# Two of eight token groups computed densely for all 64 experts, six sorted and sent in two chunks instead of four

## Chip, cores and metric

One NeuronCore of a Trainium2 chip runs the whole program. The metric is device microseconds of one execution. Below, PE is TensorE, DVE VectorE, ACT ScalarE, POOL GpSimd and SP the engine that issues most DMAs.

## What is computed

A decoder of two layers on x (32 sequences of 128 tokens, 128 channels, float32): attention, wide cross attention and a quantised feed-forward; then attention, cross attention and a mixture of experts. Only the last part is touched:

```python
shared = silu(x @ sg_w.T) * (x @ su_w.T) @ sd_w.T
scores = sigmoid(x @ gate_w.T) + gate_bias
...                                   # 4 of 8 expert groups, then 6 of 64 experts
topk_w, topk_i = lax.top_k(masked_scores, K)
comb = zeros((T, E)).at[arange(T)[:, None], topk_i].add(topk_w / (topk_w.sum(-1) + 1e-08))
h = silu(einsum('th,eih->eti', x, eg_w)) * einsum('th,eih->eti', x, eu_w)
routed = einsum('eti,ehi,te->th', h, ed_w, comb)
return shared + routed                # added to x by the layer
```

T is 4096 tokens, E is 64 experts, K is 6, the inner width of an expert is 64.

## The kernel before

The tokens are 32 blocks of 128 (one sequence each), in eight groups of four. Each engine has its own program, written out in order by hand; semaphores join them, so an instruction that waits holds all that stand behind it on its engine. All weights of the experts lie in SBUF.

*Routing* of a group (`route`, 16 steps on DVE): normalised tokens are transposed and multiplied by the gate on PE (`transpose_inputs`, `logits`), ACT makes scores, DVE picks the six experts and their weights `w`. `ranks` on PE and `rank` on DVE give each chosen pair its place among its expert's tokens; `starts`, `list_tiles`, `table` and `slots` give the row numbers of a whole chunk.

*Sending.* For each block and each of its six choices POOL issues one indirect DMA, which scatters the 128 tokens into the rows of `slots_in` in DRAM (L2481). Each expert's rows are filled up to whole tiles of 128.

*Rounds.* A round loads eight such tiles (SP, 512 KB), transposes them (L1986), multiplies each by its expert's gate and up weights (L2000), applies silu (ACT) and the product (DVE), transposes (L2007), multiplies by the down weights (L2016) and stores to `slots_out`.

*Gathers and combines.* POOL issues six indirect DMAs per block that gather the rows back (L2493), into a ring of four buffers; DVE adds them, weighted, to x (`combine`, L2346). A chunk's gathers wait for all of that chunk's stores.

`SPANS` cuts the groups into chunks (0), (1 to 3), (4 to 6), (7). A chunk needs as many rounds as its tiles can at worst be: 11, 17, 17 and 11, 56 in all. Group 0 is routed within cross attention (`tail`). The shared expert follows behind the last round, one group at a time, from transposes made anew. POOL's program here is: all scatters, then all gathers.

Of the kernel before, what the change touches and what calls it, by code (L numbers as in the profile page):

```python
# [1862 lines left out]
SPANS = (0, 1), (1, 4), (4, 7), (7, 8)  # L1863
# [15 lines left out]
LAST_OF = [FIRST_OF[chunk] + rounds_of(chunk) - 1 for chunk in range(len(SPANS))]  # L1879


def chunk_of(g):

    return [chunk for chunk, (first, end) in enumerate(SPANS) if first <= g < end][0]


class ExpertSemaphores:

    def __init__(self, sem, stage):
# [7 lines left out]
        self.logits = sem(f"{stage}_logits")  # L1897
        self.scores = sem(f"{stage}_scores")
        self.ranked = sem(f"{stage}_ranked")
        self.placed = sem(f"{stage}_placed")  # L1900
        self.listed = sem(f"{stage}_listed")
        self.tabled = sem(f"{stage}_tabled")
        self.tables = sem(f"{stage}_tables")
# [16 lines left out]
        self.shared_t = sem(f"{stage}_shared_t")  # L1920
        self.shared_s = sem(f"{stage}_shared_s")
        self.shared_in = sem(f"{stage}_shared_in")
        self.shared_silus = sem(f"{stage}_shared_silus")
        self.shared_products = sem(f"{stage}_shared_products")
        self.shared_out = sem(f"{stage}_shared_out")
        self.shared_added = sem(f"{stage}_shared_added")
# [3 lines left out]
AHEAD = 3  # L1930


def moe_tensor(pe, nc, m, s):

    due = {"scores": 0, "placed": 0, "tables": 0}
    experts = {}

    def misc_read():

        wait(pe, s.scores, due["scores"])  # L1940
        wait(pe, s.placed, due["placed"])
        wait(pe, s.tables, due["tables"])
# [8 lines left out]
    def logits(g):  # L1951
        pe.wait_ge(s.x_f, g + 1)
        for q in range(GB):
            last = nc.tensor.matmul(m.misc[:, q * E:q * E + E], m.xf[:, q * 128:q * 128 + 128],
                                    m.gate_w[:], start=True, stop=True)
        last.then_inc(s.logits, 1)
        due["scores"] = g + 1

    def ranks(g):
        misc_read()  # L1960
        pe.wait_ge(m.s.route, ROUTE_STEPS * g + ROUTE_STEPS - 1)
        if g == 0:
            pe.wait_ge(s.tables_in, m.tables_loads)
# [8 lines left out]
        due["placed"] = g + 1  # L1972

    def table(chunk):
        misc_read()
        pe.wait_ge(s.listed, chunk + 1)
# [3 lines left out]
        due["tables"] = chunk + 1  # L1980

    def tiles_in(n):
        pe.wait_ge(s.tile_in[n % XBUFS], 16 * (n // XBUFS) + 16)
        for k in range(2):
# [4 lines left out]
    def gate_up(n):  # L1989
        chunk, r = ROUNDS[n]  # L1990
        if r == 0:
            pe.wait_ge(s.tables, chunk + 1)
# [17 lines left out]
    def down(n):  # L2010
        pe.wait_ge(s.hidden_s, 2 * n + 2)
        wait(pe, s.low_tiles, n)
# [8 lines left out]
    def body(n):  # L2021
        chunk, r = ROUNDS[n]
        if r == 0:
            tiles_in(n)
        gate_up(n)
        between(n)
# [5 lines left out]
        after(n)  # L2032
        if n == LAST_OF[chunk]:
            down(n)

    def between(n):
        if n in (AHEAD + 2, AHEAD + 4, AHEAD + 6):
            ranks(3 + (n - AHEAD) // 2)

    def after(n):  # L2040
        if n == 1:
            transpose_inputs(4)
        elif n == 2:
            logits(4)
        elif n in (AHEAD, AHEAD + 2, AHEAD + 4):
            transpose_inputs(5 + (n - AHEAD) // 2)
        elif n in (AHEAD + 1, AHEAD + 3, AHEAD + 5):
            logits(5 + (n - AHEAD) // 2)

    def shared_tokens(g):  # L2050
        for q in range(GB):
            last = nc.tensor.transpose(m.turn[0][:, q * 128:q * 128 + 128], m.xh[:, GB * g + q, :], m.ident[:])
        last.then_inc(s.shared_t, 1)

    def shared_gate_up(g):
        pe.wait_ge(s.shared_s, g + 1)
        wait(pe, s.shared_products, g)
        for k in range(2):
            last = nc.tensor.matmul(m.bank[k][:], m.shw[:, k, :], m.xt8[:, 0:512], start=True, stop=True)
        last.then_inc(s.shared_in, 1)  # L2060

    def shared_down(g):
        pe.wait_ge(s.shared_products, g + 1)
        wait(pe, s.shared_added, g)
        for q in range(GB):
            last = nc.tensor.matmul(m.out_bank[0][:, q * 128:q * 128 + 128], m.h[:, g % 2, q * 128:q * 128 + 128],
                                    m.shw[:, 2, :], start=True, stop=True)
        last.then_inc(s.shared_out, 1)

    def tail(b, c):  # L2070
        if (b, c) == (27, 0):
            transpose_inputs(0)
        if (b, c) == (28, 0):
            logits(0)
        if (b, c) == (31, 1):
            ranks(0)

    def run():
        transpose_inputs(1)
        logits(1)  # L2080
        table(0)
        transpose_inputs(2)
        logits(2)
        ranks(1)
        transpose_inputs(3)
        logits(3)
        ranks(2)
        ranks(3)
        table(1)
        pe.wait_ge(s.weights_in, m.expert_loads)  # L2090
        for n in range(NR):
            if n == FIRST_OF[1]:
                table(2)
                ranks(7)
                table(3)
            body(n)
        shared_tokens(0)
        wait(pe, s.low_tiles, NR)
        for g in range(G):
            shared_gate_up(g)  # L2100
            if g + 1 < G:
                shared_tokens(g + 1)
            if g > 0:
                shared_down(g - 1)
        shared_down(G - 1)
# [4 lines left out]
def moe_scalar(act, nc, m, s):  # L2110

    def copy_inputs(g):
        act.wait_ge(s.x_t, g + 1)
        nc.scalar.copy(m.xf[:], m.misc[:]).then_inc(s.x_f, 1)

    def routing_scores(g):
        act.wait_ge(s.logits, g + 1)
        act.wait_ge(m.s.route, ROUTE_STEPS * (g - 1) + 1)
# [1209 lines left out]
```

## Time and profile before

| | |
|---|---|
| median of three runs | 2000.07 us (1996.82 to 2004.47) |
| profiled execution, span | 2000.6 us; its own time is taken as this span |
| busy, PE / DVE / ACT / POOL | 1713.8 / 1342.0 / 1223.9 / 942.7 us |
| MoE part, after cross attention | about 1490 to 2000.6 us |

In the rows further down, times are microseconds from the start of the span; a row gives the start and length of a group of instructions on one engine, what it writes and reads, and in brackets the idle time ahead of it with what ended it. A float32 matmul leaves two records (two passes), a transpose one.

### The profile page before, as it was taken

Reading aid. Unit: us, or ns where it says so; the run is one execution under the profiler, and the core shown is the slowest. Engines: PE = TensorE matmul, PEld = TensorE weight load, DVE = VectorE, ACT = ScalarE, POOL = GpSimd, SP = SyncE. Lnnn points to the kernel's source line nnn. Section 1 sums busy time; section 2 is a strip of 40 time slices with the busy share of each in tenths; the row PEclk is TensorE's granted clock in tenths of the full one; section 3 lists DMA queues with packets and bytes.
Section 4 is the critical chain, followed back from the end, with each engine's and each line's share of the span. In section 5 each row is a group of like instructions: output and inputs, shape, how many; then the busy total and the mean of one; then the engine's idle time right before and its main releaser. Section 6 shows DMA issues by size and latency. Waiting matters only on the chain.

```text
span 2000.6 us, 46446 instructions
## 1 busy us (share of the span) xinstructions
PE 1713.8 (86%) x15613; PEld 1436.5 (72%) x15613; DVE 1342.0 (67%) x3995; ACT 1223.9 (61%) x2893; POOL 942.7 (47%) x1220
## 2 busy tenths in 40 slices
PE   6999999999999999998328999999974759896863
PEld 4877778888888888875127787878753759895842
DVE  4667767777766666656887778766678576475543
ACT  3666567776777777765873666787742636563520
POOL 2555544444444444430002655522107777777776
PEclk7999999999999999999759999999976989998986
DMA  6533497000000000000003344456613537675632
GB/s 180 170 113 114 131 348 237 2 2 2 2 2 2 2 2 2 2 1 1 0 0 111 100 123 130 118 152 184 176 30 107 184 134 269 214 259 180 200 110 73
DMA packets 156593, 208.47 MB, mean 104 GB/s; under 512 B 19069, under 2 KB 125757, under 8 KB 156221
## 3 DMA queue, kind: packets, MB, share of 16 engines
q1 hardware_dynamic: 137916, 175.54, 28.2%
q0 software_dynamic: 12288, 25.19, 4.1%
q10 hardware_dynamic: 6160, 4.78, 0.7%
q8 instruction: 134, 2.20, 0.5%
q14 instruction: 95, 0.77, 0.1%
HBM read 96.74 MB, written 108.95 MB: 103 GB/s over the span
## 4 chain that ended last, share of the span: by engine, by line
PE 65%; POOL 9%; DVE 9%; issue 6%; ACT 4%; SPq 3%; DMA 3%; ACTq 0%; POOLq 0%; DVEq 0%
POOL yk L2493 7%; PE bank L1000 6%; PE score_banks L285 6%; PE bank L1016 6%; PE score_banks L989 5%; PE bank L941 5%; PE bank L942 4%; PE bank L943 4%; PE bank L296 4%; PE score_banks L2000 3%; PE score_banks L267 3%; PE bank L1986 2%; SPq L202 2%; PE score_banks L266 1%; PE score_banks L2016 1%
## 5 line engine op out<-in xcount | busy, mean ns | idle before, releaser
L1439 POOL TENSOR_TENSOR pw<-ew,rw 128x410 f32<-128x410 f32 x256 | 222.5, 869 | 369.3 <-DVE rw L1289 369.3
L465 ACT ACTIVATE pt<-score_banks 128x512 f32<-128x512 f32 (+1 forms) x384 | 229.7, 600 | 115.6 <-PE score_banks L285 115.0
L1153 ACT ACTIVATE ew<-score_banks,nmax 128x205 f32<-128x205 f32 x512 | 217.4, 434 | 103.2 <-DVE nmax L1282 101.9
L579 DVE TENSOR_REDUCE nmx<-score_banks 128x4 fp32r<-128x512 f32 (+1 forms) x288 | 171.6, 596 | 123.1 <-PE score_banks L267 120.1
L731 POOL TENSOR_SCALAR_AFFINE_SELECT pt<-pt 128x512 f32<-128x512 f32 x256 | 164.6, 644 | 167.1 <-ACT pt L465 167.0
L285 PE MATMUL score_banks<-q_pack,k_diag 128*128 128x128 f32 (+1 forms) x1536 | 238.4, 279 | 0.4
L2481 POOL DMA_INDIRECT slots_in<-xh,idx x192 | 189.7, 988 | 88.5 <-issue 57.6
L285 PEld LDWEIGHTS score_banks<-q_pack,k_diag 128*128 128x128 f32 (+1 forms) x1536 | 189.8, 181 | 46.3 <-issue 37.1
L2493 POOL DMA_INDIRECT yk<-slots_out,idx x192 | 183.5, 956 | 58.5 <-issue 57.6
L267 PE MATMUL score_banks<-k_diag,q_pack 96*128 96x512 f32 (+1 forms) x384 | 187.9, 491 | 1.2 <-DVE nmx L575 0.7
L1162 ACT COPY pwt<-bank 128x512 f32<-128x512 f32 x256 | 150.1, 586 | 46.9 <-PE bank L1000 46.9
L1000 PE MATMUL bank<-ident,pw 128*128 128x128 f32 (+1 forms) x1024 | 159.1, 278 | 9.1 <-ACT pwt L1162 4.6
L1000 PEld LDWEIGHTS bank<-ident,pw 128*128 128x128 f32 (+1 forms) x1024 | 114.1, 144 | 59.4 <-issue 47.7
L296 PE MATMUL bank<-pt,vx 128*32 128x128 f32 (+1 forms) x3072 | 146.9, 284 | 3.4 <-POOL pt L731 2.2
L1282 DVE TENSOR_REDUCE nmax<-score_banks 128x2 f32<-128x410 f32 x256 | 135.7, 572 | 0.0
L1016 PE MATMUL bank<-pwt,vs 128*64 128x128 f32 (+1 forms) x2048 | 126.7, 275 | 0.0
L2000 PE MATMUL score_banks<-experts,xt 128*128 x896 | 117.2, 286 | 6.0 <-issue 5.9
L2346 DVE SCALAR_TENSOR_TENSOR x<-yk,wk,x 128x128 f32<-128x128 f32 x192 | 67.7, 353 | 79.2 <-DMA yk<-slots_out,idx 49.3
L1016 PEld LDWEIGHTS bank<-pwt,vs 128*64 128x64 f32 (+1 forms) x2048 | 112.1, 136 | 10.4 <-issue 10.4
L2000 PEld LDWEIGHTS score_banks<-experts,xt 128*128 128x128 f32 x896 | 109.7, 200 | 12.1 <-issue 11.9
L575 DVE CUSTOM_DVE_ANT_0 masked<-score_banks,causal 128x128 bf16<-128x128 f32 x384 | 87.9, 286 | 42.1 <-PE score_banks L267 42.0
L296 PEld LDWEIGHTS bank<-pt,vx 128*32 128x32 f32 (+1 forms) x3072 | 91.1, 111 | 24.2 <-issue 13.2
(396 smaller groups left out, 4375.3 us busy)
## 6 DMA issues: line engine op xcount, KB each, us to landing
xr<-slots_in SPq DMA_DIRECT2D x56, 512.0 KB
slots_out<-yr SPq DMA_DIRECT2D x56, 512.0 KB, 3.1
slots_in<-zero SPq DMA_DIRECT2D x2, 8704.0 KB, 51.2
q_rows<-q_hi SPq DMA_DIRECT2D x96, 128.0 KB, 2.9
q_pack<-q_rows SPq DMA_DIRECT2D x32, 384.0 KB
slots_in<-zero SPq DMA_DIRECT2D x2, 5632.0 KB, 33.5
experts<-in_experts SPq DMA_DIRECT2D x25, 320.0 KB, 3.8
q_rows<-q_lo SPq DMA_DIRECT2D x48, 128.0 KB, 3.0
```

What stands on the lines that cost most here:

```text
L267: nc.tensor.matmul(bank.rearrange("p (h k) -> p h k", h=HC), a.queries(b, c)[0:DATA], a.keys_of_heads(b, c)[0:DATA], start=not mask_first, ...
L285: last = nc.tensor.matmul(bank[0:a.keys, 128 * h:128 * h + 128], a.keys_of_head(b, c, h), a.queries(b, c), start=True, stop=True)
L296: last = nc.tensor.matmul(m.mixed[ROWS * h:ROWS * h + ROWS, 128 * c:128 * c + 128], m.vx[0:a.keys, u % 2, HC * c + h, :], m.pt[0:a.keys, c ...
L465: nc.scalar.activation(m.pt[0:a.keys, c, :, :].rearrange("p h t -> p (h t)"), m.flip[c % 2][0:a.keys, :], ACT.Exp).then_inc(s.exped.semaph ...
L579: nc.vector.tensor_reduce(m.nmx[:, b % 2, :, 0, c], m.score[c % 2][:, 0:HC * a.columns].rearrange("p (h k) -> p h k", h=HC)[:, :, 0:a.keys ...
L1000: last = nc.tensor.transpose(m.turned[0:rows, at:at + 128], m.pw[:, n, h, 128 * part:128 * part + rows], m.ident[:])
L1016: last = nc.tensor.matmul(m.mix[XD * h:XD * h + XD, at:at + 128], m.vs[0:rows, half, k, part, head:head + XD], m.pwt[0:rows, n, probs:prob ...
L1153: last = nc.scalar.activation(m.ew[:, n % 2, h, :], score_bank(m, n, h), ACT.Exp, bias=m.nmax[:, n // 2, 2 * (n % 2) + h:2 * (n % 2) + h + 1],
L1439: nc.gpsimd.tensor_tensor(m.pw[:, n, :, :], m.ew[:, n % 2, :, :], m.rw[:, n % 2, :].unsqueeze(2).broadcast_to([128, 2, KW]), ALU.mult)\
L2000: last = nc.tensor.matmul(m.both[:, j // 4, j % 4, :, :], m.xt8[:, 128 * j:128 * j + 128], m.gate_up[:, :, bass.ds(experts[n][j], F)], sta ...
L2481: nc.gpsimd.indirect_dma_start(out=m.slots_in[chunk_of(g)], out_offset=bass.IndirectOffsetOnAxis(ap=m.idx[:, at:at + 1], axis=0), in_=m.xh ...
L2493: nc.gpsimd.indirect_dma_start(out=m.yk[:, b % GBUFS, k, :], out_offset=None, in_=m.slots_out[chunk], in_offset=bass.IndirectOffsetOnAxis( ...
```

## The change

`SPANS` becomes (1, 4), (4, 7): groups 1 to 6 are sorted and sent as before, in two chunks of 17 rounds, 34 in all. Groups 0 and 7 are computed for every expert. A *unit* is one block of 128 tokens with eight of the 64 experts: PE multiplies the block's kept transposed input by 512 columns of gate weights and 512 of up weights, ACT applies silu, DVE the product, POOL (units 0 to 9) or DVE (the others) multiplies each expert's hidden part by that token's weight for it (zero for most), PE transposes, ACT copies, and PE adds up the down products of all 64 experts in two PSUM banks over eight units. The down matmuls use 64 rows of the array each, from partitions 0 to 63 or 64 to 127 in turn. Units 0 to 31 (group 0), then 32 to 39 (the shared expert, one per group, from the inputs `xf` that are now kept) stand ahead of the rounds, units 40 to 71 (group 7) behind them. The routing of groups 1 to 6 is spread between the units, and the combines between rounds and late units.

```diff
-SPANS = (0, 1), (1, 4), (4, 7), (7, 8)
+SPANS = (1, 4), (4, 7)
+DENSE = (0, 7)
...
+    def unit_in(k):
+        wait(pe, s.unit_products, k - 1)
...
+            nc.tensor.matmul(gates, tokens, m.gate_up[:, 0, columns], start=True, stop=True)
+            nc.tensor.matmul(ups, tokens, m.gate_up[:, 1, columns], start=True, stop=True).then_inc(s.unit_in, 1)
...
+    def unit_turn(k):
+        s.wait_shared(pe, k)
+        wait(pe, s.unit_hidden, dense_before(k))
+        for p in range(4):
+            last = nc.tensor.transpose(m.bank[2][:, 128 * p:128 * p + 128], m.h[:, k % 2, 128 * p:128 * p + 128], m.ident[:])
...
+    def unit_out(k):
...
+            for p in range(4):
+                for half in range(2):
+                    rows, e = slice(F * half, F * half + F), BLOCK_UNITS * n + 2 * p + half
+                    out = m.out_bank[half][:, 128 * q:128 * q + 128].rearrange("p (a c) -> p a c", a=2)
+                    last = nc.tensor.matmul(out, turned_hidden(m, k)[rows, 128 * p:128 * p + 128],
+                                            m.down[rows, :, F * e:F * e + F], start=n == 0 and p == 0,
+                                            stop=n == BLOCK_UNITS - 1 and p == 3)
...
+        for k in range(first + 1, end + 1):
+            if k < end:
+                unit_in(k)
...
+            if is_dense(k - 1):
+                unit_turn(k - 1)
+            if first == 0:
+                routing(k - 1)
+            if k > first + 1:
+                unit_out(k - 2)
...
+    def unit_add(k):
+
+        dve.wait_ge(s.unit_out, k + 1)
...
+        for r in range(5 * k, min(5 * k + 5, ROUTE_STEPS * EARLY_ROUTES)):
+            if r in (ROUTE_STEPS + 7, 2 * ROUTE_STEPS + 7):
+                rank(r // ROUTE_STEPS)
+            route(1 + r // ROUTE_STEPS, r % ROUTE_STEPS)
+        if k == 10:
+            rank(3)
+            starts(0)
+            slots(1)
...
+        for r in range(3 * (k - 15), 3 * (k - 15) + 3):
...
+                route(4 + r // ROUTE_STEPS, r % ROUTE_STEPS)
+        if k == 33:
+            rank(6)
+            starts(1)
+            slots(4)
...
+        for n in range(ROUND_COMBINES, len(SPARSE)):
+            if k == min(BEFORE_ROUNDS + max(0, (5 * (n - 12) + 12) // 2), UNITS + 1):
+                combine(SPARSE[n])
...
+        for k in range(ROUND_COMBINES):
+            if n == FIRST_OF[1] + 3 + (3 * k + 1) // 2:
+                combine(SPARSE[k])
```

POOL's whole program behind cross attention, as one piece of the difference (`slots_in` and `slots_out` are the DRAM buffers, `w_early` the weights of groups 0 and 1):

```order
 L724 COPY vx<-v_store 77x16x8 x7
-L2481 DMA slots_in<-xh,idx 11264x128 x24
-L2481 DMA slots_in<-xh,idx 17408x128 x144
-L2481 DMA slots_in<-xh,idx 11264x128 x24
-L2493 DMA yk<-slots_out,idx 128x128 x192
-L3041 UNCONDITIONAL_BRANCH
+L2678 TENSOR_TENSOR h<-h,w_early 128x512 x10
+L2686 DMA slots_in<-xh,idx 17408x128 x144
+L2698 DMA yk<-slots_out,idx 128x128 x144
```

Ten multiplications now stand ahead of the first scatter, and 96 of the 384 indirect DMAs are gone.

DVE behind the last update of x by cross attention, before: the places of group 0 (`carry`, `sv`), the starts of its chunk (`n`, `ends`, `off`), and then its tile list and slots.

```order
L601 BN_STATS stats<-x 128x6
L2209 TENSOR_SCALAR xh<-x,rstd,shift 128x128 x4
L2283 COPY carry<-bank 128x64
L2284 SCALAR_TENSOR_TENSOR sv<-bank,selb 128x256
L2294 TENSOR_SCALAR n<-carry 128x64
L2295 TENSOR_SCALAR n<-n 128x64
L2296 TENSOR_SCALAR n<-n 128x64
L2297 SCALAR_TENSOR_TENSOR ends<-fresh_e,n 128x64
L2298 TENSOR_TENSOR off<-ends,n 128x64
```

And now, at the same place: the product of unit 0 (L2503), five steps of group 1's routing, the product of unit 1.

```order
L601 BN_STATS stats<-x 128x6
L2503 TENSOR_TENSOR h<-score_banks,xt 128x512
L2368 TENSOR_TENSOR sc<-sg,gate_b 128x256
L2371 TENSOR_REDUCE gs<-sc 128x32
L2374 MEMSET tmp 128x1
L2376 MAX g<-gs 128x8 x4
L2379 TENSOR_TENSOR ga<-gs,g 128x32
L2380 TENSOR_TENSOR ge<-gs,g 128x32
L2382 TENSOR_REDUCE na<-ga 128x4
L2383 SCALAR_TENSOR_TENSOR gp<-fresh_g,ge 128x32
L2503 TENSOR_TENSOR h<-bank,xt 128x512
```

The row numbers of the first chunk now come behind unit 10's product, and the routing waits for the first unit's product.

PE behind cross attention's last matmul (L314), before: the inputs and logits of group 1, the table of the first chunk, and the inputs and logits of group 2.

```order
L314 MATMUL bank<-w4o,ot 128x128
L1948 MATMUL bank<-ident,xh 128x128 x4
L1954 MATMUL bank<-gate_w,xf 128x64 x4
L1978 MATMUL bank<-ident,etab 1x128 x2
L1948 MATMUL bank<-ident,xh 128x128 x4
L1954 MATMUL bank<-gate_w,xf 128x64 x4
```

And now: the inputs of units 0 and 1 (L2049, L2050) stand between the inputs and the logits of groups 2 and 3, and unit 0's transposes (L2060) behind them.

```order
L314 MATMUL bank<-w4o,ot 128x128
L2006 MATMUL bank<-ident,xh 128x128 x4
L2049 MATMUL score_banks<-experts,xf 128x512
L2050 MATMUL score_banks<-experts,xf 128x512
L2012 MATMUL bank<-gate_w,yr 128x64 x4
L2006 MATMUL bank<-ident,xh 128x128 x4
L2049 MATMUL bank<-experts,xf 128x512
L2050 MATMUL bank<-experts,xf 128x512
L2012 MATMUL bank<-gate_w,yr 128x64 x4
L2060 MATMUL score_banks<-ident,h 128x128 x4
```

Group 1's inputs and logits have moved into cross attention, and the logits of groups 2 and 3 stand each behind a unit's input.

## Rows read from the trace of the kernel before

**Rows 1.** The page: two of its groups (busy us, mean ns, idle before)

```profile
L1439 POOL TENSOR_TENSOR pw<-ew,rw 128x410 f32<-128x410 f32 x256 | 222.5, 869 | 369.3 <-DVE rw L1289 369.3
...
L2346 DVE SCALAR_TENSOR_TENSOR x<-yk,wk,x 128x128 f32<-128x128 f32 x192 | 67.7, 353 | 79.2 <-DMA yk<-slots_out,idx 49.3
```

**Rows 2.** Busy us of PE, PEld, DVE, ACT, POOL by stretch; granted clock, DMA

```profile
1491.00:1530.00 39.00, 13.45 (x85) 10.51 (x86) 35.51 (x151) 2.90 (x6) 24.98 (x24) 0.50 0.12 40
1640.00:1720.00 80.00, 79.26 (x712) 78.80 (x712) 46.80 (x79) 53.11 (x97) 61.30 (x62) 1.00 0.71 241
```

**Rows 3.** Scatters, gathers by line: ns min/median/max, first, last start; idle us, times

```profile
L2481 POOL DMA_INDIRECT slots_in<-xh,idx x192: 954/958/1815, 1497.3 to 1749.5; - x192
...
  issue: 57.6, 189
  DVE idx L2328: 30.9, 3
...
L2493 POOL DMA_INDIRECT yk<-slots_out,idx x192: 940/944/1253, 1750.8 to 1991.5; - x192
```

**Rows 4.** Timeline of DVE: the last update of x by cross attention

```profile
1489.40 0.29 DVE L596 TENSOR_TENSOR x<-bank,x 128x128 f32<-128x128 f32 x1 [1.82 <-PE bank L314]
```

**Rows 5.** Timeline of the end: the last combine

```profile
1994.07 2.29 DVE L2346 SCALAR_TENSOR_TENSOR x<-yk,wk,x 128x128 f32<-128x128 f32 x6 [5.18 <-DMA yk<-slots_out,idx]
```

**Rows 6.** Timeline of PE: one round of the steady stretch

```profile
1663.67 1.95 PE L2000 MATMUL score_banks<-experts,xt 128*128 x16
...
1666.33 1.06 PE L2016 MATMUL score_banks<-experts,ht 128*128 x8
...
1668.12 0.60 PE L2007 MATMUL score_banks<-ident,h 128*128 128x128 f32 x4
1668.55 1.95 PE L2000 MATMUL score_banks<-experts,xt 128*128 x16
```

**Rows 7.** First transposes of chunks 1 (the chain) and 2 (timeline of PE)

```profile
1637.64 1.90 PE bank L1986 x8
...
1731.33 0.90 PE L1986 MATMUL bank<-ident,xr 128*128 128x128 f32 x3 [6.36 <-DMA xr<-slots_in]
```

**Rows 8.** The chain: float32 matmuls of 512 columns in the feed-forward

```profile
927.71 2.58 PE score_banks L1816 x6
```

**Rows 9.** Timeline of PE: 64-row matmuls of the wide attention, and what follows

```profile
575.60 1.66 PE L989 MATMUL score_banks<-ks,qs 64*128 64x205 f32 x16
577.19 0.38 PE L941 MATMUL bank<-kvt_hi,wide_hi 128*128 128x256 f32 x1
577.41 0.28 PE L942 MATMUL bank<-kvt_lo,wide_hi 128*128 128x256 f32 x1
577.53 0.28 PE L943 MATMUL bank<-kvt_hi,wide_lo 128*128 128x256 f32 x1
```

**Rows 10.** Timeline: group 1's transposes and scores, a table load, a silu, a multiplication

```profile
1491.90 1.09 PE L1948 MATMUL bank<-ident,xh 128*128 128x128 f32 x4 [2.54 <-DVE sv L2284]
...
1495.67 0.38 ACT L2119 ACTIVATE sg<-bank 128x256 f32<-128x256 f32 x1 [2.06 <-PE bank L1954]
...
1485.80 1.28 ACT L2187 ACT_TABLE_LOAD   x1
...
1665.66 0.60 ACT L2127 ACTIVATE sl<-score_banks 128x512 f32<-128x512 f32 x1 [0.60 <-PE score_banks L2000]
...
1668.93 0.55 DVE L2336 TENSOR_TENSOR eq<-sv,val 128x384 f32<-128x384 f32 x1
```

**Rows 11.** Timeline of DVE: slots of group 0, and the routing of group 1

```profile
1493.91 0.42 DVE L2316 SCALAR_TENSOR_TENSOR sq<-sv,off 128x256 f32<-128x256 f32 x1
...
1496.27 0.18 DVE L2328 TENSOR_TENSOR idx<-idx,iv 128x24 int32<-128x24 int32 x1
...
1499.86 0.40 DVE L2224 TENSOR_TENSOR sc<-sg,gate_b 128x256 f32<-128x256 f32 x1
...
1507.86 0.43 DVE L2224 TENSOR_TENSOR sc<-sg,gate_b 128x256 f32<-128x256 f32 x1
```

More of the change, by code:

```diff
@@ L1979, in table @@
         last.then_inc(s.tabled, 1)
-        due["tables"] = chunk + 1
+        due["tables"] = 2 * chunk + 2
+    def unit_in(k):
+        wait(pe, s.unit_products, k - 1)
+        if k == 1:
+            wait(pe, cross.updated, B)
+        gates, ups = m.unit_banks[k % 2]
+        if is_dense(k):
+            g, q, n = place_of(k)
+            tokens, columns = m.xf[g][:, 128 * q:128 * q + 128], slice(512 * n, 512 * n + 512)
+            nc.tensor.matmul(gates, tokens, m.gate_up[:, 0, columns], start=True, stop=True)
+            nc.tensor.matmul(ups, tokens, m.gate_up[:, 1, columns], start=True, stop=True).then_inc(s.unit_in, 1)
+        else:
+            tokens = m.xf[k - SHARED_FROM]
+            nc.tensor.matmul(gates, m.shw[:, 0, :], tokens, start=True, stop=True)
+            nc.tensor.matmul(ups, m.shw[:, 1, :], tokens, start=True, stop=True).then_inc(s.unit_in, 1)
@@ L2022, in body @@
         chunk, r = ROUNDS[n]
-        if r == 0:
+        if r == 0 and n > 0:
             tiles_in(n)
         gate_up(n)
-        between(n)
         if n < LAST_OF[chunk]:
@@ L2031, in body @@
         turn_hidden(n)
-        after(n)
+        if n == NR - 1:
+            pe.wait_ge(s.tiles_s, 2 * NR)
+            unit_in(BEFORE_ROUNDS)
         if n == LAST_OF[chunk]:
             down(n)
[L2036 to L2068, printed above, removed]
     def tail(b, c):
@@ L2183, in tail, with routing, units @@
             first_exponentials()
+        if (b, c) == (29, 3):
+            copy_inputs(1)
     def gap(n):
         if n == 0:
[L2187 to L2192 removed]
+            second_scores()
+        if n == 1:
+            act.wait_ge(m.s.stats, 2 * B + 1)
+            normalise(2)
+            normalise(3)
+    def routing(k):
+        if k in (2, 3):
+            normalise(k + 2)
+        if k in (5, 8):
+            copy_inputs(4 + (k - 5) // 3)
+        if k in (6, 9):
+            keep_logits(4 + (k - 6) // 3)
+        if k == 9:
+            pair_scores(4)
+        if k == 16:
+            act.wait_ge(m.s.stats, 2 * B + 2)
+        if k in (16, 17):
+            normalise(k - 10)
+        if k in (18, 20):
+            copy_inputs(6 + (k - 18) // 2)
+        if k in (19, 21):
+            keep_logits(6 + (k - 19) // 2)
+        if k == 21:
+            pair_scores(6)
+    def units(first, end):
+        for k in range(first, end + 1):
+            if k < end:
+                unit_silu(k)
+            if k > first and is_dense(k - 1):
+                unit_hidden(k - 1)
+            if first == 0:
+                routing(k)
+    def run():
+        copy_inputs(2)
+        keep_logits(2)
+        copy_inputs(3)
+        keep_logits(3)
+        pair_scores(2)
+        units(0, BEFORE_ROUNDS)
         for n in range(NR):
             body(n)
[L2195 to L2199 removed]
+        units(BEFORE_ROUNDS, UNITS)
     return tail, gap, run
@@ L2750, in program @@
         m.causal = sb("causal", [128, HC * T], BF16)
+        with ExitStack() as part:
+            over = placer(part)
+            m.xf6 = over("xf6", [128, 512])
         m.xn = sb("xn", [128, 2, C])
@@ L2871, in program @@
         m.wdn = sb("wdn", [128, FI])
+        with ExitStack() as part:
+            over = placer(part)
+            m.sgs_b = over("sgs_b", [128, 2, GB * E])
         m.ys = sb("ys", [128, NC * T])
```

469 lines of the change are left out of this document (292 added, 177 removed).

## Prediction

> **What bounds the kernel now.** All of the change lies behind the end of cross attention, whose last update of x is at 1489.40 [rows 4], so only the last 510 us count. I read that part engine by engine: the table of stages, then the lines of the stage's busiest engines, then single rounds. In the table, TensorE (PE) is full in the steady rounds, 79.26 of 80 us, but has 13.45 of 39 ahead of them; GpSimd (POOL) is busy 25 of those 39 and 61 of those 80 [rows 2]. The row counts of the two indirect-DMA lines say what that is: 192 scatters and 192 gathers, each about 0.95 us with 57.6/189 = 0.30 us of issue behind it, the first at 1497.3 and the last at 1991.5 [rows 3]. That is 384 x 1.26 = 484 us in a stretch of 495: POOL does nothing else, and nearly never pauses. Its waits for slot numbers from VectorE (DVE), 30.9 us over three, are mostly the one ahead of the first. So POOL bounds the mixture-of-experts (MoE) part from its first scatter to its last gather; ahead of it lie 8 us, and behind it 9: landing, the last combine to 1996.36 [rows 5], the store.
>
> **What goes.** Groups 0 and 7 no longer travel: 2 x 4 x 6 = 48 scatters and 48 gathers, 96 x 1.26 = 121 us of POOL. Rounds fall from 56 to 34: 22 x 4.88 us of TensorE (two starts of the same line at 1663.67 and 1668.55 [rows 6]) = 107 us. Two of the three chunk boundaries go, each with a TensorE pause like the 6.36 us at 1731.33 [rows 7]. The old shared expert at the end goes too; it lay under the gathers and gives nothing by itself.
>
> **What comes: the unit.** 64 dense units and 8 shared ones. A dense unit is, on TensorE, two matmuls of 512 columns, four transposes, and eight matmuls of 64 rows by 128 columns.
> - 512 columns: six records take 2.58 us, two records to a matmul, so 0.86 us each at the full clock [rows 8]; two are 1.72.
> - Four transposes: from 1668.12 to 1668.55, 0.44 [rows 6].
> - Eight matmuls of 64 rows: at 128 rows eight take 1.79 (1666.33 to 1668.12 [rows 6]). The wide attention has 64-row matmuls that alternate between the two halves of the array and two banks, as the new ones do: 16 records of 205 columns in 1.59 us, 0.099 each [rows 9]. Alone, 205 columns would cost 0.43 x 205/512 = 0.172. So pairs run at 0.58 of the price, and 16 records of 128 columns come to 0.58 x 1.79 = 1.03. Bounds: 0.9 if pairs overlap entirely, 1.79 if not at all; I take 1.03, since that row has the same form.
> - Change of form: behind the 64-row matmuls the next one takes 0.22 to its successor where 0.12 is usual [rows 9]: 0.1 once per unit.
>
> Sum 3.3 us per dense unit. By the Trainium skill, "TensorEngine Tiling (Array Packing)", Key Properties, a change of tiling mode drains the engine, which speaks against this change: two changes per unit. The trace agrees at 0.1 us; at a drain on both sides the unit would be 3.4 and the sum 5 us longer.
>
> A shared unit is 1.72 + 4 x 0.22 = 2.6. ScalarE (ACT) has two 512-wide operations in a unit, 0.6 each [rows 10], and DVE a product and a share, each about 0.7 by the 384-wide row of 0.55 [rows 10]: both lie under 3.3. What hides their chain: between the input of unit k and its transposes TensorE has the output of k-2 and the input of k+1, 2.75 us, against 0.8 + 0.8 + 0.7 = 2.3 for silu, product and share. That holds while DVE is free.
>
> **The path, in clock times of the profiled execution (span 2000.6, which is also the median of the runs, 2000.07).**
> A. *First product of a unit: 1504.5.* ACT does the logits of groups 2 and 3 before the first silu, and DVE's routing now stands behind the first product. Before, one group's transposes to its scores took 1491.90 to 1496.05, 4.15 us, at a granted clock of 0.50, the 1.2 GHz level [rows 2, 10]. Two groups 8.3; two unit inputs between them, half beside ACT's copies, 3; pair sigmoid 0.6, table load 1.28, silu 0.6, product 0.7. Sum 14.5 behind 1489.7, so 1504.5 rounded. DVE idles through it.
> B. *First scatter: 1550 instead of 1497.35.* It needs the routing of groups 1 to 3, cut in pieces of five steps between units 0 to 9. DVE's work: 3 x 8.0 us of routing (1499.86 to 1507.86 [rows 11]), three ranks of 1.0 and the starts 1.3 (estimates: three and five instructions, 0.42 for 256 columns and half of it for 64, by [rows 11]), one slots of 2.5 (1493.91 to 1496.45 [rows 11]), ten products 7, one share and one add 1.4: 39. Each rank on DVE waits for its matmuls on TensorE, which now stand behind a unit's share and transposes: 1.0 + 0.4 and the matmuls, less what DVE does meanwhile, 2 us each, 6. Both ends: 0 if DVE always finds them done, 12 at twice that. Sum 45. POOL multiplies the shares of these ten units, 1.0 us each by its 128x410 row of 869 ns [rows 1], beside DVE; done by DVE they would cost it 7 more.
> The Trainium skill, "SBUF — State Buffer", Who interferes with whom, says that a DVE instruction with two SBUF inputs contends with a GpSimd one that reads SBUF; the route steps have two. By that the ten units could lose a share each, 10 us, and end at 1965. No row before shows such a pair.
> C. *First round: 1657.* Units 11 to 14 carry slots, tile list and norm on DVE: 0.7 + 0.7 + 2.5 = 3.9 twice, and an estimated 8.5 for the norm's some 30 small instructions. Units 15 to 31 are TensorE's, 17 x 3.3 = 56, with 4 for the transposes, logits and ranks between them. Units 32 to 39 are DVE's again: 1.5 each for product, mark and add, 12; rank with its wait, starts, three slots, the tile list and two tables, two memsets and four steps of group 7, 16; and 3 where TensorE's 2.6 is longer. Sum 31. 1550 + 16 + 60 + 31 = 1657. The scatters of the first chunk end at 1550 + 91, land and are loaded by 1648: not the limit.
> D. *First round of the second chunk: 1754.* Before, 17 rounds with their boundary took 1637.64 to 1731.33, 93.7 [rows 7]. I add 3 for the rest of group 7's routing, which stands ahead of the first round's product on DVE. The second chunk's scatters end by 1732.
> E. *Second chunk to the second late unit: 88.5*, 1842: the 93.7 less the pause of 6.36 [rows 7], and 1.2 because that unit waits for the copies of the last round's output. The eight combines in these rounds wait for gathers that arrive 7.5 us apart; they stand 7.3 apart, 8 us behind. Hidden; without this cover they cost as before, 49.3 us over the 32 blocks, 1.5 each [rows 1].
> F. *Thirty late units: 99*, 1941. The second chunk's 72 gathers run 1842 to 1932 beside them.
> G. *Tail: 14*: last unit's input to its output 6.4, adds 0.7, last combine 2.3, store 4.2 (from the combine's end to the span's, as before [rows 5]).
> **Sum: 1955 us, 2.25% less.** POOL's gain of 121 is cut by a start 53 us later and by waits for TensorE at its two chunk ends. TensorE sets the end, which it did not before.
>
> **Rivals.**
> 1. *Quicker, 1925:* the three waits of B do not occur and A takes 11, so the first scatter is at 1540, and front units keep pace so that the scatters set the rounds: 1540 + 98 = 1638, second chunk 1733, late units at 3.0. For it: 1.72 + 0.44 + 0.9 is 3.06, and the steady rounds show TensorE 79.26 of 80 us busy [rows 2], so such loops do run without gaps. Against: DVE has 39 us of work in B whatever the rest does, and in-order ranks.
> 2. *Pairs do not overlap, 2000 or no change:* the eight matmuls at 1.79, unit 4.1; 0.8 x (17 + 30 + about 10) = 46 on top. For it: the new matmuls stream 128 columns where the row of [rows 9] streams 205, with equally many weight loads. Against: the weight loads there were no limit.
> 3. *Slower, 2040:* the unit loop is bound by its own chain and not by TensorE. It is 1.72 + 0.8 + 0.8 + 0.7 + 0.5 + 0.8 + 1.03 = 6.4 us end to end; if DVE, which waits in order for unit outputs, takes away half the overlap, a unit is 4.8, and 1.5 x 57 = 85 us come on top. It decides at 4.1 us per unit, where the gain of 45 is gone. For it: DVE stood idle behind gathers in the second chunk before, 49.3 us [rows 1], an in-order wait of the same kind. Against: the cover of 2.75 us over 2.3.
>
> **How the numbers follow.** Forecast (1928 to 1990) 0.68; rival 1 0.15; rival 2 0.09; rival 3 0.08. Half a per cent, 10 us, is about what a measurement can tell (the three runs spread over 7.6 us). Faster needs under 1990: 0.68 + 0.15 = 0.83, and a little of rival 2: 0.84. Same 0.08, slower 0.08. Below, the range takes in rival 1 with 10 us to spare for its unknown waits, 1915; above, the bound of unpaired matmuls in the late units alone, 1955 + 30 x 0.8 = 1979, with the 13 us by which A to C may be short: 1992. Outside are perhaps 0.04 below and 0.14 above.
>
> **What the changed profile would show.** First indirect DMA near 1550; a dense unit every 3.3 us in the late stretch, with the 64-row line at about 1.0 us per eight; rounds at 4.88; the first round near 1657, held by TensorE or DVE rather than by the load; the second chunk near 1754; a last gather near 1935, ahead of the last unit. A first scatter behind 1565, units beyond 4.1 us, or combines that wait for gathers in the late units would make the forecast wrong.

## The result and the profile after

The changed kernel takes 1977.2 us (median of four runs, 1973.04 to 1989.24) beside 2002.27 for the kernel before: ratio 0.9892, 95% interval 0.9856 to 0.9928. That is 1.1% faster where 2.25% was forecast. The profiled execution spans 1976.3 us, 21.3 more than the 1955 of the sum.

The steps of the sum can be read off one by one. First GpSimd's two lines, which answer to [rows 3]:

```profile
L2686 POOL DMA_INDIRECT slots_in<-xh,idx x144: 954/958/1618, 1554.9 to 1741.5; - x144
...
L2698 POOL DMA_INDIRECT yk<-slots_out,idx x144: 940/944/1413, 1761.3 to 1954.2; - x144
...
  DMA slots_out<-yr: 18.9, 1
  DVE x L2494: 11.0, 5
```

GpSimd no longer sets the end: it waits 18.9 us for the first chunk's last store and 11.0 for VectorE to free a buffer. The first scatter comes at 1554.9 instead of 1550, and the last gather is issued 22 us ahead of the end. The next rows are TensorE's timeline of one steady dense unit, from its input's first matmul at 1871.64 to the next one's at 1875.08 (of the 64-row matmuls one record of the first, the second and the last pair stands here):

```profile
1871.64 1.12 PE L2049 MATMUL score_banks<-experts,xf 128*128 128x512 f32 x2
1872.60 1.02 PE L2050 MATMUL score_banks<-experts,xf 128*128 128x512 f32 x2
1873.46 0.60 PE L2060 MATMUL score_banks<-ident,h 128*128 128x128 f32 x4
1873.99 0.37 PE L2073 MATMUL score_banks<-experts,xr 64*128 64x128 f32 x1
1874.20 0.27 PE L2073 MATMUL score_banks<-experts,xr 64*128 64x128 f32 x1
...
1874.87 0.27 PE L2073 MATMUL score_banks<-experts,xr 64*128 64x128 f32 x1
1875.08 1.13 PE L2049 MATMUL bank<-experts,xf 128*128 128x512 f32 x2
```

A unit is 3.44 us, without any idle time. The pairs start 0.11 us apart (0.67 us for the six steps from 1874.20 to 1874.87), as single records of 128 columns do, so eight 64-row matmuls take 0.88: the two of a pair overlap entirely. But 0.1 is lost at each of four places: from the last transpose to the first pair (0.53 where four transposes take 0.44 in [rows 6]), from the first pair to the second (0.21), behind the last pair (0.20 to the next input), and at that input's first matmul (0.96 to the next, where 0.86 is usual). 1.72 + 0.44 + 0.88 + 0.4 = 3.44.

The same timeline at the joints between units and rounds, first the first round, then the chunk boundary, then the first late units:

```profile
1664.89 2.00 PE L2103 MATMUL score_banks<-experts,xt 128*128 x16
...
1673.24 1.11 PE L2110 MATMUL score_banks<-ident,h 128*128 128x128 f32 x4 [5.48 <-DVE h L2608]
1674.15 3.72 PE L2103 MATMUL score_banks<-experts,xt 128*128 x16
...
1680.81 1.95 PE L2103 MATMUL score_banks<-experts,xt 128*128 x16
...
1749.73 1.95 PE L2103 MATMUL score_banks<-experts,xt 128*128 x16
...
1764.06 1.33 PE L2089 MATMUL bank<-ident,xr 128*128 128x128 f32 x5 [6.75 <-DMA xr<-slots_in]
...
1766.04 3.78 PE L2103 MATMUL score_banks<-experts,xt 128*128 x16
...
1857.76 1.10 PE L2049 MATMUL bank<-experts,xf 128*128 128x512 f32 x2 [0.83 <-issue]
...
1864.95 0.67 PE L2060 MATMUL score_banks<-ident,h 128*128 128x128 f32 x4 [3.08 <-DVE h L2513]
1867.56 1.76 PE L2049 MATMUL bank<-experts,xf 128*128 128x512 f32 x2
```

Behind each of the first two waits a round's sixteen records take 3.7 to 3.8 us instead of 1.95. Stretches of the granted clock (the number behind POOL's busy time) show why:

```profile
1672.00:1678.00 6.00, 4.76 (x23) 4.61 (x24) 2.73 (x6) 1.25 (x3) 4.48 (x6) 0.52 0.14 46
1678.00:1683.00 5.00, 5.00 (x47) 5.00 (x46) 2.96 (x5) 3.43 (x7) 3.78 (x5) 1.00 0.33 122
1764.00:1770.00 6.00, 5.93 (x27) 5.54 (x28) 0.00 (x0) 1.33 (x3) 4.58 (x5) 0.51 0.59 210
```

Behind the idle 5.5 and 6.8 us TensorE is granted about half of full speed, the 1.2 GHz level, and 2.4 GHz again from 1678 on. Each of these two pauses costs its own length and 1.2 to 1.8 us of the next round.

What VectorE does at these joints: ahead of the first round's product it finishes group 7's routing, and at the first late unit it has twelve combine instructions in a row, with the next unit's product behind them:

```profile
1672.16 0.42 DVE L2419 TENSOR_TENSOR w_late<-sc,selb 128x256 f32<-128x256 f32 x1
1672.51 0.68 DVE L2608 TENSOR_TENSOR h<-score_banks,sl 128x512 f32<-128x512 f32 x1
...
1858.90 4.67 DVE L2494 SCALAR_TENSOR_TENSOR x<-yk,wk,x 128x128 f32<-128x128 f32 x12
1863.49 0.68 DVE L2503 TENSOR_TENSOR h<-bank,xr 128x512 f32<-128x512 f32 x1
```

And the first units, GpSimd beside VectorE:

```profile
1501.70 1.15 POOL L2678 TENSOR_TENSOR h<-h,w_early 128x512 f32<-128x512 f32 x1 [28.54 <-DVE h L2503]
1501.98 0.42 DVE L2371 TENSOR_REDUCE gs<-sc 128x32 f32<-128x256 f32 x1
...
1508.59 0.42 DVE L2402 TENSOR_TENSOR sa<-ms,m 128x256 f32<-128x256 f32 x1
1508.75 1.15 POOL L2678 TENSOR_TENSOR h<-h,w_early 128x512 f32<-128x512 f32 x1 [3.56 <-DVE h L2503]
1508.92 1.26 DVE L2403 TENSOR_TENSOR se<-ms,m 128x256 f32<-128x256 f32 x1
```

The reduction with one input keeps its 0.42 us beside the share; the comparison with two inputs, 0.42 us elsewhere, takes 1.26 and ends 0.28 us behind the share. Beside eight of GpSimd's ten shares one routing instruction with two inputs is so lengthened, by 0.42 to 0.85 us: 5.8 us in sum.

### The profile page after: what moved, and what is told of

Read it like the earlier page. It is cut to its first block, busy times and chain, and to the rows that moved or that the text cites. A ratio compares the mean times of both kernels' runs of the same rounds, so it can differ in the third digit from the quotient of the medians.

```text
span 1976.3 us, 47055 instructions
## 1 busy us (share of the span) xinstructions
PE 1788.3 (90%) x16052; PEld 1441.5 (73%) x16113; DVE 1354.5 (69%) x3951; ACT 1222.0 (62%) x2903; POOL 865.3 (44%) x1134
## 4 chain that ended last, share of the span: by engine, by line
PE 76%; DVE 10%; ACT 4%; issue 4%; SPq 2%; DMA 2%; POOL 1%; ACTq 0%; DVEq 0%; POOLq 0%
PE score_banks L285 7%; PE bank L1000 6%; PE bank L1016 6%; PE score_banks L989 5%; PE bank L941 5%; PE bank L942 4%; PE bank L943 4%; PE bank L296 4%; PE score_banks L267 4%; PE score_banks L2103 3%; PE score_banks L2073 3%; PE bank L305 2%; PE score_banks L1816 1%; PE score_banks L2121 1%; PE bank L2121 1%
## 5 line engine op out<-in xcount | busy, mean ns | idle before, releaser
L2698 POOL DMA_INDIRECT yk<-slots_out,idx x144 | 140.7, 977 | 71.9 <-issue 42.0
L2686 POOL DMA_INDIRECT slots_in<-xh,idx x144 | 144.0, 1000 | 58.2 <-issue 43.6
L1016 PEld LDWEIGHTS bank<-pwt,vs 128*64 128x64 f32 (+1 forms) x2048 | 112.0, 136 | 10.4 <-issue 10.4
L989 PE MATMUL score_banks<-ks,qs 64*128 64x205 f32 x1024 | 106.9, 346 | 1.2 <-ACT ew L1153 1.2
L1153 ACT ACTIVATION_READ_ACCUMULATOR ew<-score_banks,nmax 128x1 f32 x512 | 104.5, 204 | 0.0
L458 ACT CAST q_pack<-bank 32x512 fp32r<-32x512 f32 x96 | 55.5, 579 | 69.5 <-PE bank L274 69.4
```

The source lines that it names most:

```text
L989: last = nc.tensor.matmul(score_bank(m, n, h), m.qs[rows, n // 2, n % 2, :], m.ks[rows, n // 2, n % 2, 0:KW], start=True, stop=True)
L1016: last = nc.tensor.matmul(m.mix[XD * h:XD * h + XD, at:at + 128], m.vs[0:rows, half, k, part, head:head + XD], m.pwt[0:rows, n, probs:prob ...
L1153: last = nc.scalar.activation(m.ew[:, n % 2, h, :], score_bank(m, n, h), ACT.Exp, bias=m.nmax[:, n // 2, 2 * (n % 2) + h:2 * (n % 2) + h + 1],
```

## The experiments

The theory: the three parts that the sum had too small are a unit's change of tiling form, GpSimd's shares beside VectorE's routing, and VectorE's work at the joints. The rival to each stands in its expectation. The MoE part begins at another time in each run (the first unit's first matmul at 1489.4 in the changed kernel, 1481.6 to 1491.7 in the others), so stretches are counted from that matmul on; from there to the end the changed kernel takes 486.9 us. All are edits of the changed kernel; runs 9 and 10 repeat 5 and 8.

**1. Shares on VectorE.**

```diff
-POOL_UNITS = 10
+POOL_UNITS = 0
```

> All of a dense unit's share multiplications on VectorE; GpSimd does none. Theory (a GpSimd share holds back VectorE's instructions with two SBUF inputs, 4.6 us in sum over the first ten units): VectorE gets ten shares of 0.69 us, 6.9, and loses none of its steps any more, so the first scatter comes at 1555 to 1557.5, within 2.5 us of 1554.9, no routing step on VectorE is above 0.7 us, and the time is within 3 us of the changed kernel's. Rival (the two engines do not disturb each other, the long records are something else): VectorE only gets work, the first scatter comes 7 us later, near 1562, the long records stay, and the time grows by 5 to 7 us.

Measured: ratio 0.9867 (0.9836 to 0.9898), median 1973.36. Its scatter line:

```profile
L2686 POOL DMA_INDIRECT slots_in<-xh,idx x144: 954/958/1621, 1549.3 to 1735.5; - x144
```

From the first unit's matmul at 1486.0 that is 63.3 us, 2.2 less than the 65.5 before the edit, although VectorE has 6.9 us more to do. No routing instruction is above 0.69 any more. From the first product the scatter comes after 52.2 us instead of 54.0. Busy times in these two stretches, of the changed kernel and of run 1 (VectorE's is the third):

```profile
1500.92:1554.91 53.99, 45.61 (x314) 28.60 (x314) 42.25 (x137) 20.36 (x38) 11.08 (x10) 0.91 0.00 1
...
1497.09:1549.28 52.19, 45.18 (x314) 28.46 (x314) 43.27 (x147) 20.33 (x38) 0.00 (x1) 0.91 0.00 1
```

Without the ten shares VectorE's work is 43.27 - 6.9 = 36.4 us; beside GpSimd it is 42.25, 5.9 more, which the eight lengthened instructions account for. The rest is waiting, 11.7 against 8.9 us, and that varies by itself: runs 5 and 9, one kernel, need 53.6 and 51.4 us for this stretch. So the shares cost 5.9 us beside GpSimd and 6.9 on VectorE; the theory holds, and the rival's 7 us of delay do not occur. The 2.2 us themselves, and the 1.6 us to the end, are within what the runs can tell.

**2. Down projections with 128 rows.** The lower half of the down weights is stored one expert further, so that one slice holds experts 2p and 2p + 1 above each other; the rounds read it at two offsets.

```diff
-                for half in range(2):
-                    rows, e = slice(F * half, F * half + F), BLOCK_UNITS * n + 2 * p + half
...
-                    last = nc.tensor.matmul(out, turned_hidden(m, k)[rows, 128 * p:128 * p + 128],
-                                            m.down[rows, :, F * e:F * e + F], start=n == 0 and p == 0,
+                at = F * (BLOCK_UNITS * n + 2 * p + 1)
+                last = nc.tensor.matmul(out, turned_hidden(m, k)[:, 128 * p:128 * p + 128], m.down[:, :, at:at + F],
```

> The down projections of a dense unit as four 128-row matmuls, one for two experts at a time, in place of eight 64-row ones; for it the lower half of the down weights is laid out one expert further. Theory (each change between 128-row and 64-row form costs about 0.2 us, twice per unit): a unit falls from 3.44 to 3.05 us; 17 units ahead of the rounds and 30 behind them are TensorE's, so the rounds start 6 to 7 us earlier, and the time falls by 16 to 20 us, to about 1958. Rival (the 64-row matmuls themselves cost what is over, by their weight loads of 0.19 us, and the change of form little): 128-row matmuls load as many weights, so a unit stays at 3.3 or above and the time falls by at most 7 us.

Measured: ratio 0.9766 (0.9738 to 0.9795), median 1955.74; 468.0 us from the first unit's matmul, 18.9 less. One unit of its late stretch:

```profile
1901.12 0.60 PE L2060 MATMUL score_banks<-ident,h 128*128 128x128 f32 x4
1901.56 1.06 PE L2072 MATMUL score_banks<-experts,xr 128*128 128x128 f32 x8
1902.45 1.02 PE L2049 MATMUL bank<-experts,xf 128*128 128x512 f32 x2
...
1904.17 0.60 PE L2060 MATMUL score_banks<-ident,h 128*128 128x128 f32 x4
```

3.05 us, as expected. The four 128-row matmuls take the same 0.89 as eight 64-row ones in pairs; what is gone is the 0.4 around them, so the rival falls.

**3. Loads ahead of stores, rounds in one sequence.** SyncE's part and the combines stand here; the bodies of the rounds on TensorE, ScalarE and VectorE lose their case for a chunk's last round in the same way.

```diff
-    for chunk in range(len(SPANS)):
-        load(FIRST_OF[chunk])
-        load(FIRST_OF[chunk] + 1)
-        for n in range(FIRST_OF[chunk], LAST_OF[chunk] + 1):
-            if n + 2 <= LAST_OF[chunk]:
-                load(n + 2)
-            if n > FIRST_OF[chunk]:
+    load(0)
+    load(1)
-                store(n - 1)
-        store(LAST_OF[chunk])
+    for n in range(NR):
+        if n + 2 < NR:
+            load(n + 2)
+        if n > 0:
+            store(n - 1)
+    store(NR - 1)
...
-            if n == FIRST_OF[1] + 3 + (3 * k + 1) // 2:
+            if n == FIRST_OF[1] + 5 + (3 * k + 1) // 2:
```

> The rounds of both chunks run as one sequence: the second chunk's first loads are issued ahead of the last stores of the first, and TensorE, ScalarE and VectorE go on without draining; the eight combines among the rounds stand two rounds later. Theory (the pause of 6.75 us at the chunk boundary is an order on SyncE's queue, and what follows runs at half clock for some us more): no pause above 3 us at the boundary, first matmuls of the second chunk near 1752, time 8 to 12 us less. Rival (the second chunk's rows arrive that late anyway, since the scatters end at 1742.5 and the loads share the DMA engines with them): the pause moves by a round or two but stays, and the time falls by 3 us or less.

Measured: ratio 0.9794 (0.9763 to 0.9826), median 1959.88; 468.8 us from the first unit's matmul, 18.1 less, half as much again as the upper end expected. The boundary, with the second chunk's first transposes at 1752.37:

```profile
1750.58 1.95 PE L2103 MATMUL score_banks<-experts,xt 128*128 x16
1752.37 1.04 PE L2089 MATMUL bank<-ident,xr 128*128 128x128 f32 x8
```

The pause is gone: from the last round of one chunk to the first of the next it is now 4.9 us, where it was 16.3 (1749.73 to 1766.04), 11.4 less. The slow rounds behind it save 1.3. The second chunk's last fourteen intervals take 69.7 us instead of 72.2, where 14 x 4.88 is 68.4. The other 2.9 us lie ahead of the rounds, in the first chunk and behind the last round, and no run ties them to the edit. The rival falls. The prediction had this pause in its sum, taken over with the old rounds; it explains nothing of the miss, but it was there to be had.

**4. VectorE's work moved off the joints.**

```diff
-        if 39 <= k < 43:
-            for n in range(4 * (k - 39), 4 * (k - 39) + 4):
-                route(7, n)
...
+        if n < ROUTE_STEPS // 2:
+            route(7, 2 * n)
+            route(7, 2 * n + 1)
...
-            if k == min(BEFORE_ROUNDS + max(0, (5 * (n - 12) + 12) // 2), UNITS + 1):
+            if k == BEFORE_ROUNDS + (0, 1, 3, 4, 6, 8, 11, 13, 16, 18, 21, 23, 26, 28, 31, 33)[n - ROUND_COMBINES]:
```

> Group 7's sixteen routing steps stand in the first eight rounds, two in each, instead of ahead of the first round; the sixteen late combines are spread so that no unit has two. Theory (TensorE waits for VectorE at both joints, 5.5 us in the first round and 3.1 at the first late units, each with a slow restart behind it): both waits go, the second round starts 5 to 6 us earlier, the late units 3 to 5 us, and the time falls by 7 to 10 us. Rival (the moved work only makes the rounds longer, since VectorE is busy in 49 of 80 us there with four waits in a row): rounds grow to 5.2 us for eight rounds, 2.5 us, and the time falls by 4 us or less.

Measured: ratio 0.9812 (0.9786 to 0.9839), median 1964.14; 476.5 us, 10.4 less. The first round:

```profile
1664.47 1.95 PE L2103 MATMUL score_banks<-experts,xt 128*128 x16
...
1667.84 0.66 PE L2110 MATMUL score_banks<-ident,h 128*128 128x128 f32 x4 [0.54 <-DVE h L2605]
1668.71 2.05 PE L2103 MATMUL score_banks<-experts,xt 128*128 x16 [0.21 <-issue]
...
1673.69 1.95 PE L2103 MATMUL score_banks<-experts,xt 128*128 x16
```

The first two rounds take 4.2 and 5.0 instead of 9.3 and 6.7; the first three late units 11.0 instead of 14.3. 5.0 + 1.7 + 3.3 = 10. Of the other rounds with routing in them one takes 5.60 and the rest 4.88 to 4.98, so the rival falls.

**5 and 9. All four together.**

> The four edits before it together: shares on VectorE, down projections with 128 rows, one sequence of rounds with loads ahead of stores, group 7's routing in the rounds and the late combines spread. By the theory they hit different stretches, so the gains add, 2 + 19 + 18 + 10 = 49 us, until GpSimd's stream sets the end again: 144 scatters from about 1553, then 144 gathers behind the first chunk's last store near 1745, 181 us each, so the last gather is issued near 1926 and the end is 9 us later. That gives 1935, about 41 us below the changed kernel, with GpSimd's pauses near zero from the first gather on. Rival (the gains are the same time counted more than once, since each pause only passed on to the next joint): at most the largest single one, 1955.

> The four edits together once more, beside the next run on one chip: 1945 to 1948 us, with the gathers' first issue some 270 to 274 us behind the first unit's first matmul.

Measured: ratios 0.9729 (0.9702 to 0.9756) and 0.9741 (0.9716 to 0.9766), medians 1946.77 and 1947.45. This is the fastest version: 2.6% less than before and 9 us less than the best single edit, but 12 us more than expected, between the theory's 1935 and the rival's 1955. GpSimd's gathers and the last combine of run 5:

```profile
L2692 POOL DMA_INDIRECT yk<-slots_out,idx x144: 940/944/1329, 1760.4 to 1942.5; - x144
...
1944.98 2.29 DVE L2489 SCALAR_TENSOR_TENSOR x<-yk,wk,x 128x128 f32<-128x128 f32 x6 [3.19 <-DMA yk<-slots_out,idx]
```

As the theory said, GpSimd's stream sets the end again: 182 us without a pause, and VectorE waits 3.19 us for the last block. The expectation erred on its start. The second chunk's transposes, now queued ahead of the first chunk's last down projections on TensorE, wait 8.65 us for loads that wait for the last scatter (issued at 1740.1); so the first chunk's last store, and with it the first gather, comes at 1760.4 and not near 1745. The pause that edit 3 had removed is back, from 1736.16 to the next round at 1751.91. The gains did not add because the four edits take time from TensorE, and GpSimd's stream stands beside it: 188 us of scatters from 1552.1 on and 182 us of gathers. Run 9 repeats this: median and first gather (271.1 us behind the first unit's matmul) are as expected.

**6. Eight routing steps to a unit.** On top of edit 1, with the ranks and the slots moved along:

```diff
-        for r in range(5 * k, min(5 * k + 5, ROUTE_STEPS * EARLY_ROUTES)):
+        for r in range(8 * k, min(8 * k + 8, ROUTE_STEPS * EARLY_ROUTES)):
...
-        if k == 10:
+        if k == 7:
             rank(3)
```

> Shares on VectorE as in the first of these runs, and routing in eight steps to a unit instead of five, so that the rank of group 3 and the slots stand behind unit 7 instead of unit 10. Theory (the first scatter is paced by the units in order, each step of routing waiting for the unit ahead of it, and not by the sum of VectorE's work): the first scatter comes three units, some 9 to 11 us, earlier than in that run, 1538 to 1541, and the time does not change by more than 4 us, since nothing waits for the scatters. Rival (VectorE's 39 us of work ahead of the first scatter set it, as the prediction had it): the order of the same work changes nothing, the first scatter stays within 4 us of 1549.3.

Measured: ratio 0.9900 (0.9867 to 0.9933), median 1981.84. The first scatter is at 1547.3, that is 56.1 us behind the first unit's matmul at 1491.2, 7.2 earlier than in run 1, between the two expectations and nearer the theory's 9 to 11. But it does not show a pace of units alone. From the first product on the stretch shrinks by 7.0 us, to 45.2, and VectorE is busy 38.9 us of it instead of 43.3: products and shares of three units no longer stand ahead of the scatter. That is 4.4 us of work and 2.6 of waits, so the sum of VectorE's work remains the larger part. And the time did not stay: 492.0 us to the end, 6.7 more. In the first 60 us from the first unit's matmul TensorE is busy 44.05 instead of 50.53: each unit's share now stands behind eight steps, so the units go slower, and the first round comes 181.1 us behind that matmul instead of 174.5: the 6.7 are lost there.

**7. The halves apart.**

```diff
-            for p in range(4):
-                for half in range(2):
+            for half in range(2):
+                for p in range(4):
```

> The eight 64-row matmuls of a dense unit in another order: four on the upper half of the array, then four on the lower, instead of by turns. Theory (a pair on different halves overlaps entirely, so that eight take the time of four): without the turns each takes its own 0.22 us, eight take 1.76 instead of 0.88, a unit 4.3 instead of 3.44, and the time is 35 to 45 us above the changed kernel's, 2010 to 2020. Rival (the two halves run beside each other in any order, or not at all): a unit stays at 3.44 and the time does not change.

Measured: ratio 0.9996 (0.9963 to 1.0028), median 2000.34, 23 us above the changed kernel's where 35 to 45 were expected. The 64-row line of a unit, and the next input:

```profile
1902.13 0.82 PE L2073 MATMUL score_banks<-experts,xr 64*128 64x128 f32 x5
1902.69 0.37 PE L2073 MATMUL bank<-experts,xr 64*128 64x128 f32 x1
1902.79 0.27 PE L2073 MATMUL score_banks<-experts,xr 64*128 64x128 f32 x1
...
1903.12 0.72 PE L2073 MATMUL bank<-experts,xr 64*128 64x128 f32 x5
1903.77 1.13 PE L2049 MATMUL bank<-experts,xf 128*128 128x512 f32 x2
```

The line takes 1.64 instead of 1.09 and the unit 3.99, less than the 4.3 expected: in the middle the last matmuls of one half still run beside the first of the other. The rival falls. Still, half a microsecond per unit, in an order that computes the same, takes back the whole gain of the change. The prediction's second and third rival had put that point near here, at 4.1 us.

**8 and 10. All four, with eight routing steps.**

> All four edits with eight routing steps to a unit. If GpSimd's stream sets the end of the run with all four, its scatters now begin and end about 10 us earlier, but its gathers still begin behind the first chunk's last store: by the theory the second chunk no longer waits for its scatters, and the time falls by 0 to 5 us against that run, to 1930 to 1935. Rival (TensorE and VectorE set it there): no change within 3 us.

> The four edits with eight routing steps to a unit once more. If the profile of the first such run was typical (GpSimd's gathers 8 us earlier and the end with them), its median lies 3 to 8 us below that of the run beside it. Rival (the eight steps slow the first ten units, as they did without the other edits, by 6 to 8 us, and take back what the gathers gain): the two agree within 3 us, or it is slower.

Measured: ratios 0.9776 (0.9734 to 0.9819) and 0.9751 (0.9725 to 0.9777). Both profiled executions are shorter than those of runs 5 and 9 (1941.1 and 1937.1 against 1949.3 and 1945.1), with gathers 4 to 8 us earlier; but the timed runs spread over 28 and 20 us, and their medians, 1953.95 and 1949.89, are 7 and 2 us longer. Run 10's rival foretold such a median. In the profiled executions the first round does come 1.9 and 5.7 us later, as it says, but the end 8 us earlier. Whether the version is better, and what spreads it, stays open.

## Why the prediction was wrong

The order of events was right: what bounds after the change (TensorE to the end, GpSimd with slack), rounds at 4.88, and pairs that overlap. By step, in us, against the profiled execution:

| step | forecast | measured | miss |
|---|---|---|---|
| A first product | 1504.5 | 1500.9 | -3.6 |
| B to the first scatter | 45.5 | 54.0 | +8.5 |
| C to the first round | 107 | 108.2 | +1.2 |
| D to the second chunk | 97 | 101.0 | +4.0 |
| E to the second late unit | 88 | 93.7 | +5.7 |
| F thirty late units | 99 | 106.8 | +7.8 |
| G tail | 14 | 11.7 | -2.3 |

**B, "DVE's work ... 39 ... Sum 45"**, left out two things that other engines do to VectorE. The first is GpSimd's shares. The text named the conflict and put it at nothing, because "no row before shows such a pair". The trace before has such rows, far ahead of the stretch that was read. In the first layer's attention, a multiplication of 16 columns with two inputs takes 0.67 us beside a GpSimd instruction, and 0.18 elsewhere:

```profile
181.99 0.72 POOL L706 TENSOR_TENSOR x<-x,bases 128x256 f32<-128x256 f32 x1
182.08 0.67 DVE L2603 TENSOR_TENSOR t<-t,vare 128x16 f32<-128x16 f32 x1
...
185.48 0.18 DVE L2603 TENSOR_TENSOR t<-t,vare 128x16 f32<-128x16 f32 x1
```

In the changed kernel the conflict costs 5.8 us; "done by DVE they would cost it 7 more" was right (6.9), that GpSimd's were free was not. The Trainium skill, "SBUF — State Buffer", Who interferes with whom, says that a VectorE instruction with two SBUF inputs contends with a GpSimd one that reads SBUF. The trace agrees (1.26 us for 0.42, and a reduction with one input left alone). The 10 us that the prediction worked out from this rule are too many, but nearer than its own zero.

The second is ScalarE. Ahead of unit 10's silu it loads two tables for the sigmoid of later groups and back, and VectorE waits 4.1 us for that unit (in run 1, 3.7):

```profile
1544.21 1.28 ACT L2246 ACT_TABLE_LOAD   x1
...
1546.13 0.69 DVE L2503 TENSOR_TENSOR h<-score_banks,xt 128x512 f32<-128x512 f32 x1 [4.12 <-ACT xt L2246]
```

The sum has a table load in A and none in B or C. No run moves these loads, so their price is read from the trace alone. VectorE's waits were thus 11.7 us and not 6, though those for ranks were only 3.4; its own work without GpSimd's effect was 36.4 and not 39. 36.4 + 5.8 + 11.7 = 53.9. That run 1's 52.2 equals 45 + 7 is in part luck.

**F, and part of C, "Change of form ... 0.1 once per unit. Sum 3.3"**: it is 0.1 at four places, 3.44. The trace before has all four at the block of [rows 9]. From the last pair of the line ahead (575.39) to the first 64-row record it is 0.21, where 0.11 is usual. The first records take 438 ns and the typical one 333:

```profile
L989 PE MATMUL score_banks<-ks,qs x16: 331/333/438, 575.6 to 576.9; 64*128 64x205 f32 x16
```

Behind the last pair it is 0.26 for 0.17, and within the next matmul 0.22 for 0.12, the one place that the prediction named. Its 1.59 us for 16 records held two of the four: without them 1.39, and 1.39 x 128/205 = 0.87, what the pairs cost (0.88, where 1.03 was taken). So the pairs were priced 0.15 too high and the change of form 0.3 too low. Thirty units are 4.2 us. Run 2 bears it out: without the 64-row form a unit is 0.39 us shorter, and besides it takes away only one of VectorE's two adds in eight units. The Trainium skill, "TensorEngine Tiling (Array Packing)", Key Properties, has a change of mode drain the engine. The trace agrees with a cost on both sides, 0.2 us at each change; at a drain on both sides the prediction would have had 3.4.

**D, "I add 3"**: group 7's routing ahead of the first round's product costs 6.7, with a pause of 5.5 and a slow round behind it; run 4 takes both away.

**E and the rest of F**: the combines were called hidden since they come behind the gathers. No combine waits for its gather, but all stand in order on VectorE: weights of a block (1.7 us), combine (2.3), product and copy (0.7 each) are some 5.3 us in a round of 4.88. The second chunk's first two intervals lose 1.3 us, mostly to the slow clock, and its last fourteen 3.8; run 3, where the combines stand two rounds later, has 1.3 left of the 3.8, but it changes more, so their part is argued and not shown. The first late units, one with two combines, lose 3.6; run 4, which spreads them, gets 3.3 back.

**C** came out by luck, by errors that cancel: counted by TensorE's inputs, units 11 to 14 were 6 us quicker and the next seventeen 8.5 slower (2.4 of it the unit, 3.9 one unit that waits behind two more table loads of ScalarE, at 1595.7 and 1597.7); counted by VectorE's products it is 1 quicker, 6 slower, and 4 quicker behind them. **A** was 3.6 quicker: it priced both groups at the 1.2 GHz level, but the second unit's first matmul already takes 1.02 us (1495.12) where the first unit's took 1.92. **G** was 2.3 quicker.

None of the rivals happened, though what the third feared, VectorE in order holding up TensorE, did at the joints. Of what would have made the forecast wrong, none showed either (first scatter before 1565, units below 4.1, no wait for gathers in the late units); five of the seven steps came out longer, none by more than 8.5 us.

## What to carry to other kernels

Where a sum forecasts a new pipeline, price its joints as well as its steps: what each in-order engine still has to finish when the next stage begins, and the slow clock behind each pause. When a known conflict of two engines has no row in the stretch that is read, its price is not zero: look for the pair in the rest of the trace, where here it stood. A price per record from a row of many holds the ends of the block too; take the records' spacing and the ends apart. Table loads belong into the sum at every place where ScalarE changes its function; two such places cost 4.1 and 3.9 us here. Two 64-row matmuls that share the array gained nothing here over one 128-row matmul that does both: 0.88 us against 0.89, with 0.4 saved around it.

## Of the hardware, unexpected

In run 7 matmuls on different halves of the array overlap some though they are not in turns: the unit grew by 0.55 us where eight separate ones would have added 0.88. The bound came back quickly: with the time 30 us down, in run 5, GpSimd's 1.26 us per indirect DMA set the end again.
